# Expert slots: normalisation roots on ScalarE and VectorE, a third chunk clipped on ScalarE, filler rows by SyncE

## The edit

GpSimd's step keeps only the outer residual and the scatter. ScalarE takes the square root of variance plus epsilon, and VectorE its reciprocal. VectorE's step is put in another order and works on slot t-1's result first. ScalarE clips three chunks of the hidden layer and VectorE one, and the chunks' places in the two banks follow. The filler rows, which were eight indirect writes by GpSimd with an address for each partition, become eight direct transfers by SyncE, each to an address that it reads from a small table; SyncE waits for them ahead of its first slot. The scatter of a batch beside attention moves from the second to the third pair after its routing. The diff also rewrites the rounds (there is still one) and the table's arithmetic, with one more subtraction in each of the table's first two parts.

```diff
-                g.tensor_tensor(frs[:, w, 0:1], fst[:, w, 7:8], eps[:, :], ALU.add).then_inc(f_g, 1)
-                pool.wait_ge(f_g, t + 1)
-                g.tensor_tensor(frs[:, w, 0:1], frs[:, w, 0:1], minus_half[:, 0:1], ALU.pow).then_inc(f_rstd, 1)
...
+                if 0 <= t - 1:                                            # ScalarE, behind xte
+                    w = (t - 1) % NB
+                    act.wait_ge(f_stat, t)
+                    a.activation(frs[:, w, 0:1], fst[:, w, 7:8], ACT.Sqrt, bias=eps[:, :]).then_inc(f_sq, 1)
...
-                    for c in range(2):
+                    for c in range(3):
                         ins = a.activation(hcol[:, u, c, :], h_ps[(t + 1) % 2][:, 0, c * P:(c + 1) * P], ACT.Relu,
...
             def step(t):                                                  # VectorE
+                if 0 <= t - 1:
+                    w = (t - 1) % NB
+                    here = rows_in[:, (t - 1) % NR, :]
+                    dve.wait_ge(f_z, t)
+                    ge(dve, f_res, t - NB)
+                    v.scalar_tensor_tensor(out=yrow[:, w, :], in0=z_ps, scalar=here[:, ALPHA:ALPHA + 1], in1=here[:, XS:XS + D],
+                                           op0=ALU.mult, op1=ALU.add).then_inc(f_u, 1)
+                    dve.wait_ge(f_u, t)
+                    v.bn_stats(fst[:, w, 0:6], yrow[:, w, :]).then_inc(f_bn, 1)
+                    dve.wait_ge(f_bn, t)
+                    v.bn_aggr(fst[:, w, 6:8], fst[:, w, 0:6]).then_inc(f_stat, 1)
                 if 0 <= t + 1 < SLOTS:
                     u = (t + 1) % NB
                     dve.wait_ge(f_h, t + 2)
                     ge(dve, f_z, t + 2 - NB)
-                    for c in range(2, FC):
-                        ins = v.tensor_scalar(hcol[:, u, c, :], h_ps[(t + 1) % 2][:, 1, (c - 2) * P:(c - 1) * P],
-                                              w1st[:, (t + 1) % NW, F + c:F + c + 1], 0.0, ALU.add, ALU.max)
-                    ins.then_inc(f_r1, 1)
+                    v.tensor_scalar(hcol[:, u, 3, :], h_ps[(t + 1) % 2][:, 1, 0:P], w1st[:, (t + 1) % NW, F + 3:F + 4], 0.0,
+                                    ALU.add, ALU.max).then_inc(f_r1, 1)
                 if 0 <= t - 1:
+                    w = (t - 1) % NB
+                    dve.wait_ge(f_sq, t)
+                    v.reciprocal(frs[:, w, 1:2], frs[:, w, 0:1]).then_inc(f_rstd, 1)
                     dve.wait_ge(f_rstd, t)
-                    v.tensor_scalar(yrow[:, before, :], yrow[:, before, :], fst[:, before, 6:7], frs[:, before, 0:1],
+                    v.tensor_scalar(yrow[:, w, :], yrow[:, w, :], fst[:, w, 6:7], frs[:, w, 1:2],
                                     ALU.subtract, ALU.mult).then_inc(f_norm, 1)
...
-                if fills_at(n):
-                    r, experts = fills_at(n)
-                    pool.wait_ge(s_fpos, r + 1)
-                    for e in experts:
-                        g.indirect_dma_start(out=rows[r], out_offset=bass.IndirectOffsetOnAxis(ap=fpos[:, r, e:e + 1], axis=0),
-                                             in_=fill[:, :], in_offset=None).then_inc(s_fill[r], 16)
...
+                    if b1 == B:                                           # SyncE, ahead of the first slot's load
+                        sp.wait_ge(s_filled, 1)
+                        for e in range(E):
+                            end = sp.value_load(filled[0:1, e:e + 1], min_val=0, max_val=DUMMY - P)
+                            sp.dma_start(rows[bass.ds(end, P), :], fill[:, :]).then_inc(s_fill, 16)
+                        sp.wait_ge(s_fill, 16 * E)
                     sp.wait_ge(s_route, r + 1)
...
-                if q == 1 and 0 <= b - 2 < B:
+                if q == (2 if n < PAIRS else 1) and 0 <= b - 2 < B:
                     scatter(b - 2)
...
-                        ins = t_.matmul(h_ps[(t + 1) % 2][:, c // 2, c % 2 * P:(c % 2 + 1) * P], w1st[:, w, c * P:(c + 1) * P],
+                        ins = t_.matmul(h_ps[(t + 1) % 2][:, c // 3, c % 3 * P:(c % 3 + 1) * P], w1st[:, w, c * P:(c + 1) * P],
```

More of the change, by code:

```diff
@@ L37 @@
 NO_TOKEN = 1 << 20
[L39 to L43, removed]
+ROUNDS = ((B, TILES + E - 1),)
+SLOTS = TILES + E - 1
+R_FIRST = [0] + [upto for b1, upto in ROUNDS[:-1]]
+R_COUNT = [upto - first for first, (b1, upto) in zip(R_FIRST, ROUNDS)]
+CAP = B * N + P
+DUMMY = E * CAP
 W1C = F + FC + 2
 NR, NW, NB = 8, 4, 4
-def round_of(b):
-    return next(r for r, (b0, b1) in enumerate(ROUNDS) if b0 <= b < b1)
 def round_of_slot(t):
     return max(r for r in range(len(ROUNDS)) if R_FIRST[r] <= t)
+PER = 2
 def steps_at(n):
@@ L60, in steps_at @@
     top = R_FIRST[-1] - 2
-    return range(-2, 0) if n == PAIRS else range(min(3 * (n - PAIRS - 1), top), min(3 * (n - PAIRS), top))
+    return range(min(PER * (n - PAIRS) - 2, top), min(PER * (n - PAIRS + 1) - 2, top))
 def steps_after():
@@ L69, in table_at @@
 def table_at(n, kt):
-    for r, (b0, b1) in enumerate(ROUNDS):
+    for r, (b1, upto) in enumerate(ROUNDS):
         if b1 < B and kt == 3 and b1 * NP + 10 <= n < b1 * NP + 14:
@@ L75, in table_at @@
             return r, 2 * (n - PAIRS - 9) + kt // 2
[L76 to L85, removed]
     return None
@@ L123, in sandwich_program @@
 def sandwich_program(nc, x, wqk, wv, wo, rope, gb, cent_t, w1x, w2t, b2, out):
-    rows = [nc.dram_tensor(f"rows{r}", (E * cap + P, ROW), F32, kind="Internal").ap() for r, cap in enumerate(R_CAP)]
+    rows = nc.dram_tensor("rows", (DUMMY + P, ROW), F32, kind="Internal").ap()
     den_row = nc.dram_tensor("den_row", (4, N), F32, kind="Internal").ap()
@@ L146, in sandwich_program @@
         pay = keep("pay", [P, KT, ROW])
-        base = keep("base", [P, len(ROUNDS), E])
+        base = keep("base", [P, E])
+        taken = keep("taken", [P, E])
+        filled = keep("filled", [P, E], I32)
         token = keep("token", [P, TILES])
         iota8 = keep("iota8", [P, E])
-        first_row = keep("first_row", [P, len(ROUNDS), E])
+        first_row = keep("first_row", [P, E])
         iota128 = keep("iota128", [P, TILES])
-        iotas = keep("iotas", [P, max(R_SLOTS)])
+        iotas = keep("iotas", [P, max(R_COUNT)])
         tri = keep("tri", [P, E, E])
         em = keep("em", [P, E, E])
-        ex = keep("ex", [P, 5, E])
-        sl = keep("sl", [P, 3, max(R_SLOTS)])
+        ex = keep("ex", [P, 8, E])
+        sl = keep("sl", [P, 3, max(R_COUNT)])
         texp = keep("texp", [P, SLOTS], I32)
@@ L159, in sandwich_program @@
         fill = keep("fill", [P, ROW])
-        fpos = keep("fpos", [P, len(ROUNDS), E], U32)
         part = keep("part", [P, 1])
@@ L191, in sandwich_program @@
         cmp = late[:, NW * W1C + E * D:NW * W1C + E * D + E * TILES].rearrange("p (e t) -> p e t", t=TILES)
-        sa0 = late[:, 3400:3400 + max(R_SLOTS) * E].rearrange("p (s e) -> p s e", e=E)
-        sa1 = late[:, 3720:3720 + max(R_SLOTS) * E].rearrange("p (s e) -> p s e", e=E)
+        sa0 = late[:, 3400:3400 + max(R_COUNT) * E].rearrange("p (s e) -> p s e", e=E)
+        sa1 = late[:, 3720:3720 + max(R_COUNT) * E].rearrange("p (s e) -> p s e", e=E)
         attn = ExitStack()
@@ L333, in sandwich_program @@
         q_route = sem("q_route")
-        q_scat = [sem(f"q_scat{r}") for r in range(len(ROUNDS))]
-        s_fpos = sem("s_fpos")
+        q_scat = sem("q_scat")
+        s_filled = sem("s_filled")
         s_route = sem("s_route")
@@ L339, in sandwich_program @@
         r_p = sem("r_p")
-        s_fill = [sem(f"s_fill{r}") for r in range(len(ROUNDS))]
+        s_fill = sem("s_fill")
         s_dummy = sem("s_dummy")
@@ L352, in sandwich_program @@
         f_stat = sem("f_stat")
-        f_g = sem("f_g")
+        f_sq = sem("f_sq")
         f_rstd = sem("f_rstd")
@@ L370, in scattered @@
             if b >= 0:
-                eng.wait_ge(q_scat[round_of(b)], 16 * KT * (b + 1 - ROUNDS[round_of(b)][0]))
+                eng.wait_ge(q_scat, 16 * KT * (b + 1))
         def sent(eng, t):
@@ L430, in _ @@
             sp.wait_ge(r_p, 2)
-            for r in range(len(ROUNDS)):
-                sp.dma_start(rows[r][E * R_CAP[r]:E * R_CAP[r] + P, :], fill[:, :]).then_inc(s_dummy, 16)
+            sp.dma_start(rows[DUMMY:DUMMY + P, :], fill[:, :]).then_inc(s_dummy, 16)
             def loads_at(n):
@@ L438, in loads_at @@
                 top = R_FIRST[-1]
-                return range(0, 2) if n == PAIRS - 1 else range(min(2 + 3 * (n - PAIRS), top), min(5 + 3 * (n - PAIRS), top))
+                first = 2 + PER * (n - PAIRS)
+                return range(0, 2) if n == PAIRS - 1 else range(min(first, top), min(first + PER, top))
             def load_slot(t):
@@ L443, in load_slot @@
                 if t == R_FIRST[r]:
-                    b0, b1 = ROUNDS[r]
+                    b1, upto = ROUNDS[r]
+                    if b1 == B:
[4 more added lines that the diff above has]
+                        sp.wait_ge(s_fill, 16 * E)
                     sp.wait_ge(s_route, r + 1)
```

(59 more changed lines are left out.)

## The program it belongs to

```python
def layer(x):                                  # x: (8, 512, 128), float32
    x = x + layernorm(attention(layernorm(x)))             # 16 heads of 64, rotary embedding
    x = x + layernorm(moe(layernorm(x)))
    return x

def moe(f):                                    # 8 experts, each token goes to one
    e = argmax(f @ centroids.T)
    alpha = sigmoid(the largest affinity)
    h = relu(expert_layernorm(f)[e] @ w1[e].T + b1[e])     # 128 -> 512
    y = f + h @ w2[e].T + b2[e]                            # 512 -> 128
    return alpha * y + (1 - alpha) * f
```

## Baseline

| what | before |
|---|---|
| median of 3 runs | 1182.14 us (1181.52 to 1182.37) |
| time of the profiled execution | 1180.07 us |
| span of the profiled execution | 1178.2 us |
| TensorE matmul busy | 1044.4 us (89%) |
| VectorE busy | 709.4 us (60%) |
| ScalarE busy | 585.8 us (50%) |
| GpSimd busy | 744.3 us (63%) |
| chain that ended last: TensorE, GpSimd | 68%, 14% |

### Profiler output for the unedited kernel

The page is one execution under the profiler, slowest core; times in us unless marked ns, Lnnn a source line. Parts: engine busy times, 40 slices in busy tenths (PEclk is TensorE's granted clock), DMA queues, the critical chain, the costliest instruction groups (busy, mean ns, idle before and its releaser), DMA issues.

```text
span 1178.2 us, 18922 instructions
## 1 busy us (share of the span) xinstructions
PE 1044.4 (89%) x6037; PEld 571.5 (49%) x6037; DVE 709.4 (60%) x1272; ACT 585.8 (50%) x877; POOL 744.3 (63%) x599
## 2 busy tenths in 40 slices
PE   2699999999999999999999999999999995157773
PEld 1355545555554555454545454545554431156763
DVE  2467666766766676667667766766676622335553
ACT  3256555665466546654665466456644551123331
POOL 5246656685668566856686668575757664436775
PEclk9999999999999999999999999999999996579997
DMA  4112223222322232223222322232224223166651
GB/s 132 36 46 56 56 64 83 56 56 56 101 56 63 49 107 58 56 57 100 56 56 65 91 56 56 56 91 57 56 55 110 56 58 98 60 174 171 164 163 42
DMA packets 79183, 90.68 MB, mean 77 GB/s; under 512 B 36442, under 2 KB 53854, under 8 KB 79088
## 3 DMA queue, kind: packets, MB, share of 16 engines
q1 hardware_dynamic: 75280, 79.42, 27.0%
q0 software_dynamic: 3808, 10.05, 2.2%
HBM read 44.83 MB, written 11.49 MB: 48 GB/s over the span
## 4 chain that ended last, share of the span: by engine, by line
PE 68%; POOL 14%; issue 6%; ACT 5%; DVE 3%; DMA 2%; SPq 1%; POOLq 0%; DVEq 0%
PE bank L1138 18%; PE st_ps L1121 8%; PE bank L1162 5%; PE bank L1153 5%; PE mx_ps L1098 5%; PE st_ps L1123 4%; PE st_ps L1125 4%; PE st_ps L1127 4%; POOL out L630 3%; POOL rows L614 2%; PE bank L1064 2%; PE bank L1066 2%; PE bank L1065 2%; PE bank L1090 2%; POOL frs L623 2%
## 5 line engine op out<-in xcount | busy, mean ns | idle before, releaser
L900 DVE TENSOR_REDUCE mxp<-mx_ps 128x2 f32<-128x1024 f32 x256 | 313.2, 1224 | 272.7 <-PE mx_ps L1098 272.0
L574 POOL TENSOR_TENSOR psums<-probs 128x1024 f32<-128x1024 f32 x128 | 307.2, 2400 | 199.6 <-PE bank L1153 168.3
L736 ACT ACTIVATE probs<-st_ps 128x1024 f32<-128x1024 f32 x256 | 261.9, 1023 | 280.7 <-PE st_ps L1127 280.6
L1138 PE MATMUL bank<-probs,vals 128*64 128x512 f32 x1024 | 247.9, 605 | 0.0
L569 POOL TENSOR_TENSOR qk<-rope_c,rope_w 128x1024 f32<-128x1024 f32 x64 | 152.5, 2382 | 26.8 <-DMA rope_w<-rope_s 26.6
L1121 PE MATMUL st_ps<-qk_hi,qk_lo 64*128 64x512 f32 x512 | 128.3, 497 | 9.0 <-ACT probs L736 8.9
L581 POOL TENSOR_TENSOR onorm<-osb,rden 128x512 f32<-128x512 f32 x64 | 84.5, 1320 | 66.0 <-PE bank L1162 59.4
L1121 PEld LDWEIGHTS st_ps<-qk_hi,qk_lo 64*128 64x128 f32 x512 | 47.8, 183 | 150.3 <-issue 135.3
L1138 PEld LDWEIGHTS bank<-probs,vals 128*64 128x64 f32 x1024 | 62.1, 136 | 111.0 <-issue 106.2
L887 DVE TENSOR_TENSOR rope_s<-bank,cs 128x512 f32<-128x512 f32 x128 | 87.9, 686 | 42.5 <-PE bank L1066 42.5
L1098 PE MATMUL mx_ps<-qk_hi 64*128 64x512 f32 x512 | 104.8, 405 | 8.9 <-DVE mxp L900 5.4
(11 more groups left out here) (153 smaller groups left out, 1465.6 us busy)
## 6 DMA issues: line engine op xcount, KB each, us to landing
rope_w<-rope_s SPq DMA_DIRECT2D x256, 128.0 KB, 2.4
rden<-rden_row SPq DMA_DIRECT2D x128, 128.0 KB, 2.9
vals<-in_w1x SPq DMA_DIRECT2D x39, 259.0 KB, 2.9
rows_in<-rows SPq DMA_DIRECT2D x39, 194.0 KB, 2.7
xraw<-in_x SPq DMA_DIRECT2D x8, 256.0 KB, 2.9
xq<-in_x SPq DMA_DIRECT2D x8, 256.0 KB, 4.3
w2s<-in_w2t SPq DMA_DIRECT2D x8, 256.0 KB, 3.2
probs<-in_wqk SPq DMA_DIRECT2D x4, 256.0 KB, 6.6
```

What stands on the lines that cost most here:

```text
L574: g.tensor_tensor(psums[:, half, :, :], probs[:, n % 2, 2 * half, :, :], probs[:, n % 2, 2 * half + 1, :, :], ALU.add).then_inc(pool_sum, 1)
L736: a.activation(probs[:, n % 2, kt, :, :], st_ps[:, :, :], ACT.Exp, scale=SCALE).then_inc(exp_done, 1)
L900: v.tensor_reduce(mxp[:, j % 2, qt, 0:P:DH], mx_ps[:, :, :], AX.X, ALU.max).then_inc(max_read, 1)
L1138: ins = t_.matmul(o_ps[halves(h), :], vals[:, b % 2, kt, c0:c0 + DH], probs[:, n % 2, kt, h, :], start=(kt == 0), stop=(kt == KT - 1))
```

## Forecast, written ahead of the run

GpSimd was taken to bound the slots at 3.15 us, with TensorE's 2.39 us next. From 1182 us, less 26 for slots and 2 for fillers, plus 1 for a table load, came 1155 us, range 1147 to 1166.

## Timing with the edit

New time over old: 0.9668, so faster.

| what | before | after |
|---|---|---|
| median | 1181.83 us (1181.17 to 1182.37) | 1142.32 us (1141.00 to 1144.58) |
| ratio | 1 | 0.9668, 95% interval 0.9650 to 0.9686 |
| profiled execution: time, span | 1180.07, 1178.2 us | 1141.00, 1139.2 us |
| mean time between output scatters | 3.126 us | 2.332 us |

A forecast was written before the change was run, and what follows sets the result against it.

The forecast's parts named there:

- work taken off GpSimd: In the 39 expert slots, moving addition and power off GpSimd removes 0.89 us, leaving about 2.3 us of its work.
- the slots: Expert slots after attention: from 3.15 us to 2.45 to 2.5 each, 0.68 us over 38 periods, about 26 us saved.
- the fillers: Filler writes ahead of the first slot load: SyncE can start them beside the scatters, saving 2 us.
- TensorE's 2.39 us then becomes the longest: In steady slots, TensorE's busy time per slot becomes the next limit; with waiting between engines, 2.45 to 2.5 us.
- DMA: In the slots, its share rises from 0.63 to about 0.8; late weights could keep a slot nearer 2.7 us.
- The rival, a table load around every square root: ScalarE in 39 slots: two 1283 ns loads each add 100 us, ending near 1255 us; slower given 0.06.
- one more load: ScalarE's activation table: one further load for the square root, costing about 1 us.

## Afterwards

### Why the prediction fell short

The forecast was 1155 us, within 1147 to 1166; measured were 1142.3. The direction was right, and so was the main mechanism, work taken off GpSimd; the engine named as the next limit was wrong. Two terms were too small, the slots and the fillers, each by about 4 us, and a third was missing.

**The main cause: GpSimd's chain.** GpSimd was the limit of the 39 expert slots, with power, residual and scatter issue back to back in 3.15 us, and the gain comes from taking addition and power, 0.89 us, off it. With the roots moved alone, the old order of VectorE, the old split of the chunks and GpSimd's fillers kept, the kernel took 1152.1 us instead of 1181.4, and the time from the first output scatter to the last fell from 118.8 to 90.1 us. With the whole change but the addition and the power back on GpSimd, the slots were 3.13 us again and the kernel took 1171.9.

**The step that failed: "TensorE's 2.39 us then becomes the longest".** The prediction took TensorE's busy 30.30 of 40 us, 2.39 us a slot, as what a slot costs there, added waiting between engines, and came to 2.45 to 2.5 us. But before the change TensorE stood still for some 0.77 us in most slots, and its busy time is longer around such a wait than without one. Its timeline before (start, length; in brackets the idle time ahead and what ended it):

```profile
1098.67 1.15 PE L1221 MATMUL bank<-w2s,hcol 128*128 x8 [0.77 <-ACT hcol L788]
...
1099.99 1.06 PE L1208 MATMUL mx_ps<-xte,vals 128*128 128x128 f32 x8
1101.82 1.15 PE L1221 MATMUL bank<-w2s,hcol 128*128 x8 [0.77 <-ACT hcol L788]
```

The first layer's eight matmuls (L1208) fill 1.06 us there up to the wait. Where the next group follows without a wait, as after the change, it begins 0.89 us after their start. The second layer's eight take 1.15 us behind the wait and 1.06 without it. So slots that follow without a wait start 2.12 us apart on TensorE after the change, and TensorE did not become the limit. GpSimd, with its remaining work, which the prediction had sized rightly at 2.3 us, and SyncE's loads, which the prediction did not price (two a slot, 2.24 us for both), held the pace between them: a slot takes 2.28 us in most cases, 2.33 on average. Over 38 intervals that is 118.8 us less 88.6, or 30.2, where 26 were forecast.

The Trainium skill says, in "Perfetto Trace Analysis", section "Identifying the Most-Contended Engine", that TensorE's room is to be judged by the arithmetic done as a share of the peak and by the busy share of its weight loads, not by that of its matmuls, since these are pipelined. The trace before agrees on the weight loads: they were busy 27.75 of 40 us, 2.18 us a slot, close to the 2.12 that a slot needs; the page expects matmuls to look smaller than they are, while here their busy time was larger than a slot's need.

How far GpSimd was the new limit was tried: without the residual addition on GpSimd (0.46 us a slot; the last sum's x left out) the kernel took 1137.5 us and the slots 2.27, a gain of 0.06 and not of 0.46. SyncE's 2.24 us hold them then. So three engines stand within 0.16 us of each other after the change.

**Fillers: 2 us forecast, 6.1 measured.** This term missed by as much as the slots. The prediction saw that SyncE could start them beside the scatters, and then guessed the size. The profile before had most of it. GpSimd issued the first of eight fillers at 1023.76, behind four scatters, 1.26 us apart, and the last landed at 1035.32. SyncE needs about 1.2 us for each as well, but starts as soon as the last ranks are known, at 1016.80, and the last lands at 1028.0. From the end of attention to the first slot's load, the two kernels traced with GpSimd's fillers take 42.1 us and the three with SyncE's 36.0.

**Missing: the scatter's new place.** Moving a batch's scatter by one pair was not priced. Six batches of attention took 698.65 us with the old place in two traces and 697.44 to 697.59 with the new in three: 1.1 us. No run moved the scatter alone, so this cause is argued and not shown.

**Right: DMA and the table.** DMA was put at about 0.8 in the slots and stands at 0.79. It cost little: TensorE waited for late rows five times, 3.8 us in all. The rival, a table load around every square root, did not come about. ScalarE loads one table more, 1283 ns, ahead of the first root at 1039.95, and none between the later roots, clips and scalings. The first slot's reciprocal waits 1.21 us for it, so the 1 us forecast for one more load was about right. The Trainium skill, "ScalarE: Activation LUTs", section "Table sets: the hidden batching unit", says that cheap functions such as relu, copy and identity are in every set, and that the square root is in another set than the exponential. The trace agrees with both, by that one further load behind attention's exponentials.

The terms add up: 30.2 for the slots, 6.1 for the fillers and 1.1 for the scatter are 37.4 of the 39.0 us between the two profiled spans. The other 1.6 are an earlier start of attention (0.6), a shorter landing of the first rows (0.6), a shorter end (0.6), less some small losses; no run tells whether the change made them.

### What to carry to other kernels

When an engine issues without a gap in every period, what it sheds is won until the next engine's own period, and that period is to be read from instructions that follow each other without a wait, not from a busy time that is cut by waits. Look for it on every engine, the one that issues the loads too. Small operations on one column are cheap to move: GpSimd's addition and power held it 0.89 us a slot, while the square root took 0.29 us on ScalarE and the reciprocal 0.16 us on VectorE, both of which had room. Count also where a chain of issues begins: the same eight fillers, about as far apart, ended 6 us sooner because they no longer stood behind four scatters in one queue.

### What the runs showed that was not expected

A scatter on GpSimd that follows an addition which it depends on starts 0.79 to 0.81 us after it, in every slot, while scatters that depend on nothing new follow each other with 0.30 us between them. So of the 2.28 us that GpSimd still needs for a slot, a third is neither the addition nor the scatter. Without the addition, where a scatter waits for VectorE, the two closest still start 1.83 us apart, with 0.85 us between them.

The end of attention is not equally long in all executions, and TensorE's granted clock differs there. From the seventh batch's attention output to the eighth's, the last, it took 76.6 us before and 76.7 after, but 78.4 with only the roots moved, 78.1 with the whole change but the power on GpSimd, and 79.4 with the whole change but no residual addition. The windows of the kernel with the power on GpSimd and of the kernel after, in this order, over the same stretch (busy PE, PEld, DVE, ACT, POOL with counts, granted clock, DMA share, GB/s):

```profile
965.00:975.00 10.00, 8.88 (x47) 3.50 (x43) 3.35 (x8) 3.33 (x5) 4.70 (x2) 0.83 0.28 83
```

```profile
965.00:975.00 10.00, 8.88 (x52) 3.74 (x50) 2.90 (x6) 3.91 (x5) 4.72 (x3) 1.00 0.28 83
```

In the first the clock is at its lower level, 1.2 GHz, for part of the 10 us; in the second it stays at 2.4, with TensorE as busy in both. Read in steps of 2 us, the first has a granted clock of 0.54 and 0.60 from 971 to 975 and of 1.00 on both sides. The kernel without the residual addition has the same dip (0.60 and 0.54), and the one with only the roots moved has it from 973 to 979 (0.73, 0.50, 0.92). In the kernels before and after, the clock stays at 1.00 until TensorE runs out of work, near 983 and 981.

So the three executions with the dip are the three with the long end. Some 4 us at little over half the clock fit the extra 1.4 us of the kernel with the power on GpSimd, but only a part of the 2.7 without the residual addition, and nothing was tried that would move the dip. Whether it also spreads the times after the change over 3.6 us is open: the mean granted clock of the whole run is 0.972 in the shortest (1141.00) as in the longest (1144.58).
